# A cross-attention kernel: layout turns moved from TensorE to DMA transposes, and the queries stacked through HBM

## The diff under test

Three kinds of transpose leave TensorE and become DMA transposes of float16 data in SBUF: the rest columns (five times a tile, 128 x 256 elements), the split input rows (once, 128 x 1280) and the output operand (once 128 x 1280 of text, once 128 x 256 of image part). For this the high and low parts are taken before the transpose, from SBUF, not after it from PSUM. The scale by 2^14 of the exponentials moves into the exponent's bias. The second transpose bank in PSUM becomes free, and `transpose_main` alternates between two. The image part is packed in two 128-row operands and takes two matmuls a half in place of three. The queries are written to HBM by one DMA and read back stacked by four, in place of sixteen from SBUF to SBUF. The low part of the input rows goes from VectorE to GpSimd, that of the output from VectorE to GpSimd too; ScalarE loses the copies of transposed PSUM data and gains the high parts of the rest columns, the input rows, the text and the image part. SyncE issues all of it in one stream in a new order.

```diff
 SyncE
+            def transpose_x(n):
+                sp.wait_ge(x_lo, n + 1)
...
+                sp.dma_start_transpose(xT[:].rearrange("p a c s -> p (a c) s"),
+                                       x_hl[:].rearrange("p a c -> p (a c)")).then_inc(ld_xT, 16)
+            def write_queries(n, u):
                 for bank in range(2):
                     sp.wait_ge(q_hi[bank], n + 1)
                     sp.wait_ge(q_lo[bank], n + 1)
-                for hl in range(2):
-                    for j in range(HG):
-                        for k in (2 * hl, 2 * hl + 1):
-                            sp.dma_start(q_stack[32 * k:32 * k + 32, u, j, :],
-                                         q_hl[32 * j:32 * j + 32, hl, :]).then_inc(ld_qs[u], 16)
+                sp.dma_start(q_back[u], q_hl).then_inc(st_q[u], 16)
+            def stack_queries(n, u):
+                sp.wait_ge(st_q[u], (n - u + 2) * 8)
...
+                for k in range(4):
+                    sp.dma_start(q_stack[32 * k:32 * k + 32, u],
+                                 q_back[u, :, k // 2, :].rearrange("(j d) n -> d j n", j=HG)
+                                 ).then_inc(ld_qs[u], 16)
+            def transpose_rest(i, par):
+                sp.wait_ge(rest_lo, i + 1)
...
+                sp.dma_start_transpose(rT[:, par], e_rest[:, par].rearrange("p a n -> p (a n)")
+                                       ).then_inc(ld_rT[par], 16)
+            def transpose_text(n):
+                sp.wait_ge(text_lo, n + 1)
...
+                sp.dma_start_transpose(oT[:, 0:2 * CC], o_hl[:, 0:PIP]).then_inc(ld_text, 16)
+            def transpose_pip(n):
+                sp.wait_ge(pip_lo, n + 1)
+                sp.sem_inc(oT_go, 1)
+                sp.dma_start_transpose(oT[:, 2 * CC:], o_hl[:, PIP:]).then_inc(ld_pip, 16)
...
+                for g in range(NG):
+                    if g == 0 and not before(n, 2):
+                        transpose_text(n - 2)
+                    transpose_rest(n * NG + g, (u * NG + g) % 2)
...
+                    if g == 0 and queries_next:
+                        write_queries(n + 1, 1 - u)
+                    if g == 1 and not before(n, 2):
+                        transpose_pip(n - 2)
+                    if g == 2 and queries_next:
                         stack_queries(n + 1, 1 - u)
+                    if g == 3 and loads_ahead(n):
+                        transpose_x(n + 2)
 GpSimd
-                nc.gpsimd.tensor_tensor(rest_up, src, up, ALU.mult).then_inc(rest_scaled, 1)
-                nc.gpsimd.tensor_tensor(e_rest[:, :, HI], src, up, ALU.mult).then_inc(rest_hi, 1)
-                pool.wait_ge(rest_scaled, i + 1)
                 pool.wait_ge(rest_hi, i + 1)
-                nc.gpsimd.tensor_tensor(e_rest[:, :, LO], rest_up, e_rest[:, :, HI], ALU.subtract
-                                        ).then_inc(rest_lo, 1)
+                nc.gpsimd.tensor_tensor(parts[:, :, LO], e[:, g, :, 0:32].rearrange("p (a h) t -> p a h t", a=2),
+                                        parts[:, :, HI], ALU.subtract).then_inc(rest_lo, 1)
+                nc.gpsimd.tensor_tensor(x_hl[:, LO], x_hat, x_hl[:, HI], ALU.subtract).then_inc(x_lo, 1)
+                nc.gpsimd.tensor_tensor(o_hl[:, TXT:PIP], text.rearrange("p h d -> p (h d)"), o_hl[:, 0:TXT],
+                                        ALU.subtract).then_inc(text_lo, 1)
 ScalarE
-                act.wait_ge(rT_psum, i + 1)
-                copy(rT[:, par].rearrange("p a s -> p (a s)"),
-                     ps[:, BANK_T + 1, 0:P].bitcast(F16)).then_inc(rT_ready, 1)
+            def rest_high(i, par, g):
...
+                copy(parts[:, :, HI], e[:, g, :, 0:32].rearrange("p (a h) t -> p a h t", a=2)).then_inc(rest_hi, 1)
 VectorE
-            def out_low(n):
-                dve.wait_ge(oT_hi, n + 1)
-                nc.vector.tensor_tensor(oT[:, LO], ps_m[:, 0:C + P].rearrange("p (c s) -> p c s", c=CC + 1),
-                                        oT[:, HI], ALU.subtract).then_inc(oT_lo, 1)
 TensorE
-            def transpose_out(n, queries_out=None):
...
-            def transpose_rest(i):
...
-            def transpose_x(n):
...
+            def image_product(n, h, b):
+                cols = slice(h * HALF, (h + 1) * HALF)
+                if h == 0:
+                    pe.wait_ge(ld_pip, 16 * (n + 1))
...
+                for half in range(2):
+                    last = nc.tensor.matmul(ps[:, BANK_M + h, 0:HALF], oT[:, 2 * CC + half, :],
+                                            wv_rows[:, half, b, cols], start=False, stop=(half == 1))
...
+                pe.wait_ge(ld_rT[par], (i - par + 2) * 8)
+                for pr in range(2):
                     dst = ps[:, BANK_N + pr, 0:2 * W].rearrange("p (h w) -> p h w", h=2)[:, :, 0:WR]
```

More of the change, by code:

```diff
@@ L167, in xattn_program @@
         e = part(P, NG, HG, T)
-        e_rest = part(P, 2, 2, 2, 32, dt=F16)
-        rest_up = part(P, 2, 2, 32)
+        e_rest = part(P, 2, 2, 2 * 2 * 32, dt=F16)
         eT = part(P, 2, 2, HG * P, dt=F16)
@@ L173, in xattn_program @@
         text = part(P, HEADS, D)
-        oT = part(P, 2, CC + 1, P, dt=F16)
+        o_hl = part(P, 2 * CC * P + 2 * P, dt=F16)
+        oT = part(P, 2 * CC + 2, P, dt=F16)
+        wv_rows = part(P, 2, B, C, dt=F16)
         x_res = part(P, 2, C)
@@ L194, in xattn_program @@
         ip_w = part(P, HEADS)
-        p_ip = part(P, P)
+        p_ip = part(P, NHN)
         (R_CTX, R_WK, R_WKI, R_WV, R_WVI, R_WQ, R_WO, KF, KIF, VF, AF, GF, G2F, WQF, WOF, C1, C2,
@@ L202, in xattn_program @@
         (N_CTX, N_WK, N_WKI, N_WV, N_WVI, N_WQ, N_WO, M0) = range(8)
+        X_UP, Q_DOWN, P_UP = 2.0 ** 10, 2.0 ** -8, 2.0 ** 14
+        TXT = CC * P
+        PIP = 2 * TXT
         def F(k):
@@ new lines, in transpose_rest @@
+            def transpose_rest(i, par):
+                sp.wait_ge(rest_lo, i + 1)
+                sp.sem_inc(rT_go, 1)
+                if not (known(i) and i < 2):
+                    sp.wait_ge(prod, i - 1)
+                    sp.sem_inc(rT_go, 1)
+                sp.dma_start_transpose(rT[:, par], e_rest[:, par].rearrange("p a n -> p (a n)")
[3 more added lines that the diff above has]
+                sp.sem_inc(oT_go, 1)
+                if not before(n, 1):
+                    sp.wait_ge(y_psum, 2 * n)
+                    sp.sem_inc(oT_go, 1)
+                sp.dma_start_transpose(oT[:, 0:2 * CC], o_hl[:, 0:PIP]).then_inc(ld_text, 16)
@@ L387, in _ @@
+            def transpose_pip(n):
+                sp.wait_ge(pip_lo, n + 1)
+                sp.sem_inc(oT_go, 1)
+                sp.dma_start_transpose(oT[:, 2 * CC:], o_hl[:, PIP:]).then_inc(ld_pip, 16)
             inputs_read(sp)
+            transpose_x(0)
+            write_queries(0, 0)
             stack_queries(0, 0)
+            transpose_x(1)
+            write_queries(1, 1)
             stack_queries(1, 1)
             prepared(sp)
+            for rows, half, at, part_of in ((NHN, 0, 0, HI), (P - NHN, 0, NHN, HI), (2 * NHN - P, 1, 0, HI),
+                                            (96, 1, 2 * NHN - P, LO)):
+                first = P - NHN if (half, at) == (1, 0) else 0
+                sp.dma_start(wv_rows[at:at + rows, half], wv_hl[first:first + rows, part_of]).then_inc(ld_wv, 16)
@@ L522, in _ @@
                         text_part(n - 1, 1 - u)
-                    last_tile = known(n) and n + 1 >= NT
+                    if g == 2 and loads_ahead(n):
+                        x_low(n + 2)
                     if g == 2 and last_tile:
@@ L529, in _ @@
                         norm_inverse(n - 1, g - 3)
+                    if g == 4 and not before(n, 1):
+                        text_low(n - 1)
+            pip_low(NT - 2)
             residual(NT - 2, 0)
@@ L659, in _ @@
                         row_squares(n, n)
+                if k == job_at("v")[0]:
+                    x_high(0)
+                if k == job_at("v_rest")[0]:
+                    x_high(1)
                 if k == job_at("kip")[0]:
@@ L666, in _ @@
                 if k in BESIDE:
[L667 to L672, removed]
+                    n = BESIDE[k]
+                    q_high(n, n, 0)
+                    q_high(n, n, 1)
                 if who == "dve":
@@ L726, in exp_ip, with text_high, pip_high @@
                 nc.scalar.activation(e_ip, f_diff, ACT.Exp).then_inc(eip_ready, 1)
-            def out_high(n):
-                act.wait_ge(oT_psum, n + 1)
+            def text_high(n):
+                act.wait_ge(text_ready, n + 1)
                 if not before(n, 1):
-                    act.wait_ge(y_psum, 2 * n)
-                copy(oT[:, HI], ps_m[:, 0:C + P].rearrange("p (c s) -> p c s", c=CC + 1)
-                     ).then_inc(oT_hi, 1)
+                    act.wait_ge(ld_text, 16 * n)
+                copy(o_hl[:, 0:TXT], text.rearrange("p h d -> p (h d)")).then_inc(text_hi, 1)
+            def pip_high(n):
+                act.wait_ge(pip_ready, n + 1)
+                if before(n, 1):
```

(90 more changed lines are left out.)

191 lines of the change are left out of this document (96 added, 95 removed).

## The computation

```python
q = heads(hidden_states @ W_q)
k_t = heads(text_ehs @ W_k)
v_t = heads(text_ehs @ W_v)
probs_t = softmax(einsum('bhsd,bhtd->bhst', q, k_t) * attn_scale)
text_out = einsum('bhst,bhtd->bhsd', probs_t, v_t)          # back to (B, S, C)
attn_scores = einsum('bhsd,bhnd->bhsn', q, heads(ip_ehs @ W_k_ip)) * attn_scale
qsem = l2norm(einsum('bhst,bte->bhse', probs_t, text_ehs))
sem = einsum('bhse,bne->bhsn', qsem, l2norm(ip_ehs))
probs_ip = softmax(attn_scores + 0.5 * sem) * spatial_mask[None, None, :, None]
ip_out = einsum('bhsn,bhnd->bhsd', probs_ip, heads(ip_ehs @ W_v_ip))   # back to (B, S, C)
out = (text_out + ip_out) @ W_out + b_out + hidden_states
```

## The kernel as it stood

| what | value |
|---|---|
| time, median of 3 runs (lowest, highest) | 830.52 us (829.43, 831.67) |
| the profiled execution: own time, span | 833.82 us, 832.0 us |
| mean granted TensorE clock | 0.977 of full |
| TensorE matmul busy, VectorE, ScalarE, GpSimd | 92%, 84%, 70%, 57% |
| chain that ended last: PE, DVE, SyncE's queue, ScalarE | 74%, 14%, 4%, 1% |
| DMA: mean rate; dynamic queue's share of 16 engines | 84 GB/s; 28.0% |

### One profiled run, no edit

How to read it: one execution, slowest core, us unless ns; L and a number is a source line. 1 busy time by engine, 2 the same in 40 slices (tenths; PEclk the granted TensorE clock), 3 DMA queues, 4 the chain that set the end, 5 groups by cost and what they waited for, 6 DMA issues and landing times.

```text
span 832.0 us, 25662 instructions
## 1 busy us (share of the span) xinstructions
PE 766.7 (92%) x8509; PEld 658.1 (79%) x8509; DVE 695.3 (84%) x2584; ACT 580.3 (70%) x1593; POOL 475.1 (57%) x734
## 2 busy tenths in 40 slices
PE   4998648899999999999999999999999999999884
PEld 3666437788888888888888888888888888888772
DVE  5558858898999888989898999889888888889863
ACT  1126658777777777777777888777777787777730
POOL 1300024666666666666667666666666666666551
PEclk9999969999999999999999999999999999999997
DMA  8573121222222222222222222222222222222110
GB/s 317 205 200 132 29 80 24 64 78 79 77 75 76 76 76 76 77 79 79 79 81 81 81 81 81 71 64 72 63 79 77 76 76 76 76 76 59 53 33 32
DMA packets 49892, 70.10 MB, mean 84 GB/s; under 512 B 15320, under 2 KB 31720, under 8 KB 49840
## 3 DMA queue, kind: packets, MB, share of 16 engines
q1 hardware_dynamic: 49840, 69.45, 28.0%
HBM read 36.41 MB, written 10.49 MB: 56 GB/s over the span
## 4 chain that ended last, share of the span: by engine, by line
PE 74%; DVE 14%; SPq 4%; issue 4%; DMA 1%; ACT 1%; POOL 1%; POOLq 0%; DVEq 0%; ACTq 0%
PE ps L1197 15%; PE ps L1233 15%; PE ps L1252 14%; PE ps L1268 6%; PE ps L1209 5%; DVE area L934 4%; SPq L384 3%; DVE area L1013 3%; PE ps L1259 3%; PE ps L1235 3%; PE ps L1168 3%; PE ps L1221 2%; PE ps L1177 2%; PE ps L1185 2%; PE ps L1275 1%
## 5 line engine op out<-in xcount | busy, mean ns | idle before, releaser
L609 ACT ACTIVATE area<-ps 128x512 f16<-128x512 f32 (+7 forms) x624 | 275.8, 465 | 143.9 <-PE ps L1268 53.4
L718 ACT ACTIVATE area<-ps,area,row_c 128x150 f32<-128x150 f32 x640 | 257.6, 495 | 1.4
L1252 PE MATMUL ps<-t_main,area 128*128 128x187 f16 x1920 | 203.2, 246 | 2.6 <-ACT area L609 1.9
L507 POOL TENSOR_TENSOR area<-area,p_up 128x128 f32<-128x128 f32 x160 | 64.2, 401 | 206.8 <-ACT area L718 193.9
L934 DVE TENSOR_REDUCE area<-ps 128x4 f32<-128x600 f32 x160 | 125.1, 782 | 55.0 <-PE ps L1209 46.9
L1252 PEld LDWEIGHTS ps<-t_main,area 128*128 128x128 f16 x1920 | 157.2, 98 | 16.6 <-issue 10.5
L952 DVE CUSTOM_DVE_ANT_0 area<-ps,area 128x150 f32<-128x150 f32 x640 | 161.2, 308 | 9.4 <-PE ps L1259 9.2
L1233 PE MATMUL ps<-wo_hl,area 128*128 128x320 f16 x960 | 161.9, 303 | 6.5 <-DVE area L1013 5.8
L773 DVE SCALAR_TENSOR_TENSOR area<-ps,area 128x512 f16<-128x512 f32 (+2 forms) x256 | 158.8, 650 | 3.3 <-ACT area L609 1.5
L1197 PE MATMUL ps<-area,wq_hl 128*128 128x128 f16 x2400 | 145.7, 220 | 3.6 <-DVE area L773 3.6
L1197 PEld LDWEIGHTS ps<-area,wq_hl 128*128 128x128 f16 x2400 | 138.0, 98 | 7.8 <-issue 3.6
(11 more groups left out here) (111 smaller groups left out, 940.3 us busy)
## 6 DMA issues: line engine op xcount, KB each, us to landing
area<-area SPq DMA_DIRECT2D x512, 40.0 KB, 1.9
x_in<-in_x SPq DMA_DIRECT2D x32, 320.0 KB, 3.1
area<-in_x SPq DMA_DIRECT2D x32, 320.0 KB, 3.3
out<-area SPq DMA_DIRECT2D x32, 320.0 KB, 2.3
area<-in_L_xattn_W_k SPq DMA_DIRECT2D x2, 1280.0 KB, 10.4
area<-in_L_xattn_W_v SPq DMA_DIRECT2D x1, 2560.0 KB, 17.9
area<-in_L_xattn_W_k_ip SPq DMA_DIRECT2D x1, 2560.0 KB, 9.7
area<-in_L_xattn_W_v_ip SPq DMA_DIRECT2D x1, 2560.0 KB, 9.2
```

Of the source, the lines that this page charges most:

```text
L609: return nc.scalar.activation(o, i, ACT.Copy, scale=scale)
L718: last = nc.scalar.activation(e[:, g, j, :], src, ACT.Exp, bias=s_bias[:, par, j // 2, j % 2:j % 2 + 1], scale=row_c[:, u:u + 1])
L1252: nc.tensor.matmul(ps[:, BANK_N + pr, hh * W:(hh + 1) * W], eT[:, par, e_part, j * P:(j + 1) * P], t_main[:, t_part, b, g * HG + j, :], st ...
```

## A guess before measuring

TensorE was taken as the bound, 21.52 of 21.70 us a steady tile, so work leaving it shortens the period: 830.5 - 67 + 10 (waits) + 6 (end) = about 780 us, range 760 to 850.

## Timing with the edit

Run time went down by 1.5%.

The changed kernel takes 820.2 us (818.68 to 821.03, 4 runs) beside 831.1 us (829.43 to 833.16, 4 runs) of the kernel before on the same chip: a ratio of 0.9852, 95% interval 0.9835 to 0.9869. It is 1.5% faster, 11 us, where 50 were forecast; the time lies inside the stated range. The profiled execution took 820.88 us, its span is 819.1 us.

A forecast was written before the change was run, and what follows sets the result against it.

The forecast's parts named there:

- the stated range: Whole kernel: 760 to 850 us around a predicted 780 us; chance of faster by over 0.3% was 0.70.
- The work that leaves TensorE: Steady tile, TensorE: transposes and two of six image matmuls leave, 2.24 us a tile, 67 us over some 30 tiles.
- The prediction's other way: Rest transposes land 1 us late in each group: period 24.5 us, kernel about 925 us; chance of slower 0.27.
- the allowance of 0.3 us a tile for waits: Steady tiles: engines stay below the new 19.5 us period, VectorE by under 2 us; 10 us in all given back.
- 57 us over some 30 tiles: Steady tiles: the 67 us leaving TensorE, less 10 us given back for waits.
- VectorE's work after the change: Steady tile: VectorE loses two low parts, 0.96 us and a little less, falling from 19.46 to about 17.7 us.
- The end of the kernel: Last tiles: output passes a low part on GpSimd and a DMA landing before its product, 6 us more.

## Afterwards

### Why the prediction was right in direction and wrong in size

**The work that leaves TensorE: right.** The prediction summed 2.24 us a tile of transposes and image products. In a steady stretch TensorE's work fell from 21.4 to 19.4 us a tile, 2.0 us, and over the span from 766.7 to 706.3 us. The DMA transposes came in time, as the sum assumed: those of the rest columns land 2.3 us after their issue, and between 500 and 700 us TensorE never waits for one of them. The prediction's other way, in which they come 1 us late in each group and the kernel takes 925 us, did not come.

**Wrong: the allowance of 0.3 us a tile for waits.** This is the step that failed: "All stay below the new period of 19.5 us, but VectorE by under 2 us, so I give back about 0.3 us a tile". It compared each engine's busy time with the period, as if the engines ran side by side. They pass a group's data in a ring: maxima on VectorE, exponentials on ScalarE, transpose on TensorE, high part on ScalarE, low part on VectorE, product on TensorE, row sums on VectorE, and ScalarE's next copy behind those. As long as TensorE had 21.4 us of work for a 21.7 us tile, this ring lay almost wholly beside it. With 19.4 us the ring is the longer way: between 500 and 700 us the chain of waits (followed back from the kernel's end, at each step to what released it) leaves TensorE for 10.2 or 11.1 us in nearly every tile, and TensorE's idle time rose from 0.3 to 1.8 us a tile. The period fell by 0.58 us (21.65 to 21.07 us) and not by the 2.0 us of the work: waits took back 1.4 us a tile where 0.3 had been allowed. The 25 steady tiles give 14.4 us, and the first ones lose 4.3 again; the prediction had 57 us over some 30 tiles.

**Wrong: VectorE's work after the change.** The prediction had it fall from 19.5 to 17.7 us a tile; it fell to 18.4. The two low parts did leave, but one subtraction of the image tokens' softmax, 0.27 us before, took 1.57 us in 10 of the 25 steady tiles, beginning just behind the start of a 1.54 us pass of GpSimd and ending within 0.1 us of it. It stands in the ring, and in such a tile the way without TensorE is 11.1 us and not 10.2. The prediction took each engine's operations at the durations that they had before.

**The main cause of the measured outcome.** TensorE gave up its 2.0 us, and the ring through VectorE and ScalarE took over at 21.1 us. The number that shows it: leaving out the image tokens' softmax (eight operations on VectorE, 2.6 us a tile in all, and one small exponential on ScalarE) took the changed kernel from 820.2 to 793.0 us, 0.89 us a steady tile, while the same edit in the kernel before gave 0.32 us a steady tile. With eight unused operations of the same size put at other places of the tile instead, 15 of the 27 us came back (807.9 us). So more than half of that saving comes back with the mere amount of VectorE's work; how much of the rest is the long subtraction is open. That the ring holds the kernel is shown in this way for its VectorE part; for ScalarE's part there is only the chain of waits. The wait with the largest sum in the trace, TensorE's for the stacked queries (27.0 us over the span), was not the cause: with the read-back issued one group earlier it vanished and the kernel took 817.3 us; with that and four image operations moved behind the next maxima it took 818.2 us.

**The two halves of the change belong together.** With the DMA transposes kept and the queries restacked by the old sixteen small DMAs the kernel took 1151.8 us, in a single run: those DMAs hold SyncE's stream for 10.0 us a tile, and the transposes stand behind them. In one stream the transposes could not be had without the route through HBM, at least with the small DMAs at this place. That HBM route with the old transposes was not tried.

**The end of the kernel: the wrong sign, small.** The prediction added 6 us for a low part on GpSimd and a landing before the last products. The span behind the last unit row became 3.2 us shorter. The way that was priced is there, and smaller: before the last output product, transposes, high and low part took 3.4 us of the chain before; high part, low part on GpSimd and landing take 5.9 us now, 2.5 more. What made up for it was not taken apart. The first tiles, which the prediction did not price, became 4.3 us longer.

**What stays open.** Without the image operations the period is 20.1 us in the inner loops for 19.3 us of TensorE's work, and moving the read-back does not change that; the remaining idle is mostly in pieces of a few tenths of a microsecond behind ScalarE. Which operation of ScalarE or VectorE one would have to take out next was not tried, nor what part of the 27 us was the small exponential's, the wait for GpSimd's inverse norms or the long subtraction's. GpSimd's pass was not moved away from VectorE's small operations; that would be the first thing to try.

### What to carry to other kernels

When work is taken off the engine that is busy 99% of the time, the next limit need not be another engine's busy time: it can be the longest ring of hand-overs among the others. Here it lay at 21.1 us, between VectorE's 18.4 us of work and the old 21.7. Before pricing such a change, follow one group's data round the ring in the trace and add the operations with the gaps between them. After the change, compare the mean duration of each operation with that before: one that grew, as the subtraction beside GpSimd's pass did, shows a collision that no sum of old durations holds. And where the largest wait in the trace is a DMA's, see whether the chain of waits passes through it before mending it: here it vanished and gave 3 us.

### What the runs showed of the hardware

In the issuing stream a DMA's price went here with its kind more than with its size. On SyncE's queue, in the changed kernel (ns min/median/max) and its time to landing, first the rest columns' transpose, then the input rows':

```profile
L422 SPq DMA_TRANSPOSE area<-area x160: 1167/1177/2061, 121.3 to 789.0; - x160
...
DMA to landing us min/median/max: 2.3/2.3/5.2
```

```profile
L394 SPq DMA_TRANSPOSE xT<-x_hl x32: 1320/1347/5644, 68.2 to 746.2; - x32
...
DMA to landing us min/median/max: 3.3/3.4/9.9
```

A transpose holds the stream 1.18 us for 128 x 256 float16 elements and 1.35 us for five times as many (1.69 us for the text's, of the same 128 x 1280); a plain 40 KB copy in the kernel before holds it 0.59 us, a 160 KB read-back 0.43 us. So eight transposes cost the stream 10.1 us of a 21 us tile, and sixteen small copies cost it 10.0 us in the run that had both.

The plain write of the 320 KB of queries lands 2.2 us after issue, the transpose of the same 320 KB of input rows after 3.4 us. The Trainium skill, in "Advanced Engine Details and Errata", section "X-Bar Transpose (TRN2)", says that transpose DMAs are as fast as regular ones. For the landing this trace neither bears that out nor contradicts it: the transpose takes 1.2 us more than the write to HBM, but the plain loads of 320 KB from HBM land after 3.1 and 3.2 us, and no plain copy of this size within SBUF was run. For the issuing stream it does not hold: 1.35 us for the transpose against 0.33 to 0.44 us for the plain DMAs of 320 KB.

The Trainium skill, in "DMA: Bandwidth & Descriptors", section "Rules for kernel authors", advises to coalesce small transfers, since under 64 KB one pays mostly overhead. This case agrees: sixteen copies of 40 KB held SyncE 10.0 us, one write of 320 KB and four reads of 160 KB hold it 0.33 + 4 x 0.43, about 2.0 us.

VectorE's subtraction of 128 x 80 float32 elements, both operands in SBUF, took 0.24 us when it began before a 1.54 us pass of GpSimd over SBUF data (15 of the 25 steady tiles, at 625.38 us in the chain above, 0.1 us ahead of the pass) and 1.57 us when it began 0.06 to 0.07 us after the pass had (the other 10). That the one waits for the other is how these times read; no run was made to test it. The maxima and row sums, which read PSUM, show no such growth: row sums took 300 to 316 ns and maxima 767 to 784 ns in the whole run.
